# A scan's input in PSUM, one last layer fewer, and another start, in a hybrid scan and attention kernel on eight cores

### What is the reference?

```python
x = x + mamba(layernorm(x))      # in-projection to 2 x 256, 4 taps of convolution, scan over 16 states, gate, out-projection
x = x + ffn(layernorm(x))        # silu(w1 x) * (w2 x), gelu(h1 .), gelu(h2 .), w3; 128 -> 512 -> 512 -> 512 -> 128
x = x + attention(layernorm(x))  # keys and queries: only the first 16 tokens of a sequence; up to 3 rounds
x = x + ffn(layernorm(x))        # the same weights again

def step(h, ins):                                # the scan, for each token
    a_t, bx_t, c_t, xc_t = ins                   # a_t = exp(delta A), bx_t = delta B_in x
    h = a_t * h + bx_t
    return h, einsum('bds,bs->bd', h, c_t) + D_param * xc_t

for it in range(3):                              # the attention's rounds
    iter_out = step(qcur)
    diff = mean(abs(iter_out - prev))            # over all sequences: decides for all of them whether the rounds end
    brk = (diff < THRESH + FACTOR * diff) & (it > 0) & ~done
    attn_out = where(done, attn_out, iter_out)
    ...
```

### What does the change do?

- The product `u` goes into PSUM in place of the buffer U in SBUF: one half into bank 2, the other over the bank of B that it read. The scan reads it there and writes U. The banks of B and C change places with every step.
- T's last layer on the even core is gone. The attention's sum for the core's own sequence is written into the first 16 columns of half A's second-layer input, and A's second layer, which now takes four more PSUM banks, runs behind it. Each even core has its own sequence first among the four; the third round, the last product and the sum are done for that sequence alone.
- The taps come as one row of 4 KB in place of 512 KB, and TensorE spreads them over the partitions.
- The matrices come in two parts, and the feed-forward weights are asked for only when all four engines have entered their role's code. The role's number is the first load and is read ahead of the common units. The odd cores' first units stand right behind the branch and the rest is jumped to.
- All the engines' lists are in new orders.

```diff
 def u(h, p):
     dve.wait_ge(*E.after(f"{h}.B{p}"))
     dve.wait_ge(*made(f"{FRONT_OF[h]}.dx"))
+    if p:
+        dve.wait_ge(*V.after(f"{h}.scan{p - 1}"))
...
-    b = bank(1 + p % 2).rearrange("p (s t) -> p s t", s=2).unsqueeze(1).broadcast_to([P, DT, 2, N2])
-    ended(dve.tensor_tensor(U[:, (MIX[h].before + p) % NU, :, :, :], x, b, ALU.mult), h)
+    b = bank(b_bank(MIX[h].before + p)).rearrange("p (s t) -> p s t", s=2)
+    for d, to in enumerate((FIRST_INPUT, b)):
+        ended(dve.tensor_tensor(to, dx[:, d, :].unsqueeze(1).broadcast_to([P, 2, N2]), b, ALU.mult), h)

 def scan(h, p):
...
-    v = U[:, (MIX[h].before + p) % NU, d, s, :]
-    ended(dve.tensor_tensor_scan(v, A[:, (MIX[h].before + p) % NA, d, s, :], v, before, ALU.mult, ALU.add), h)
+    ended(dve.tensor_tensor_scan(U[:, g % NU, d, s, :], A[:, g % NA, d, s, :], inputs[:, s, :], before,
+                                 ALU.mult, ALU.add), h)

 def B_(h, p):
-    if p >= 2:
-        te.wait_ge(*V.after(f"{h}.u{p - 2}"))
+    if p:
+        te.wait_ge(*S.after(f"{h}.cc{p - 1}"))
 def C_(h, p):
     if p:
-        te.wait_ge(*S.after(f"{h}.cc{p - 1}"))
+        te.wait_ge(*V.after(f"{h}.scan{p - 1}"))

+A_WIDE = Ffn(memory_a, (6, 7), (4, 5))
+def ffn_first(q, f):
+    return A_WIDE if q == "A" and f == 1 else FFN[q]

 def fm(q, f):
+    if R.first and q == "A" and f == 1:
+        te.wait_ge(*V.after("T.xatt"))
 def xatt(_, k):
-    step(dve.scalar_tensor_tensor(FFN["T"].x1[:, :], p_q[:, 0:NT], col("ob"), spec, ALU.add, ALU.add))
+    step(dve.scalar_tensor_tensor(FFN("A", 1).x2[:, 0:EFF], p_q[:, 0:EFF], col("ob"), spec[:, 0:EFF], ALU.add, ALU.add))

+def batches(t):
+    return 1 if t == ROUNDS - 1 else NB

 def conv(_, k):
-    dve.wait_ge(taps_in, 16)
+    dve.wait_ge(*E.after("C.taps"))
+def taps_(_, k):
+    for half in range(2):
+        last = mm(bank(1 + half), one_col[0:1, 0:1].broadcast_to([1, P]), taps_row[0:1, half * H:(half + 1) * H])

 def _(sp):
+    sp.dma_start(role_sb[:, :], role).then_inc(role_in, 16)
     sp.dma_start(M[:, 0:P], mats[:, 0:P]).then_inc(ident_in, 16)
+    sp.dma_start(taps_row, taps).then_inc(taps_in, 16)
     sp.dma_start(x_extra[:, :], extra).then_inc(extra_in, 16)
-    sp.dma_start(role_sb[:, :], role).then_inc(role_in, 16)
...
-    sp.dma_start(WC[:, :, :].rearrange("p k n -> p (k n)"), taps).then_inc(taps_in, 16)
     sp.dma_start(x_own[:, :], own).then_inc(own_in, 16)
-    sp.dma_start(M[:, P:], mats[:, P:]).then_inc(mats_in, 16)
+    sp.dma_start(M[:, P:FRONT_MATS], mats[:, P:FRONT_MATS]).then_inc(mats_in, 16)
+    sp.wait_ge(arrived, 4)
     for k in range(WPARTS):
         sp.dma_start(staged[:, k * WPART:(k + 1) * WPART], fmats[:, k * WPART:(k + 1) * WPART]).then_inc(w_in_parts[k], 16)
+    sp.dma_start(M[:, FRONT_MATS:], mats[:, FRONT_MATS:]).then_inc(rest_in, 16)

+NEAR = {"pe": 3, "act": 2, "dve": 1, "pool": 1}
+def by_role(e, k, common, first, near, second):
+    e.wait_ge(role_in, 16)
+    is_first = e.to_reg(e.value_load(role_sb[0:1, 0:1]))
+    common()
+    e.br_eq(is_first, 0, on_true=f"near_{k}", on_false=f"__if_{k}_true")
+    with nc.body(f"near_{k}", valid_engines=[e.engine]):
+        near()
+        e.br(f"__if_{k}_false").branch_hint(ahead)
...
-    act.wait_ge(*ROLES[0].V.after("T.fres0"))
-    act.dma_start(specT, FFN["T"].x3[:, :]).then_inc(spec_stored, 16)
```

More of the change, by code:

```diff
@@ L50 @@
 WPART = NFMAT // WPARTS
-COMMON = {"pe": "", "act": "", "dve": "C.cent C.pick", "pool": "C.mean C.eps C.one"}
+FRONT_MATS = MAT_AT["w_dt"][1]
+COMMON = {"pe": "", "act": "", "dve": "C.cent", "pool": "C.mean C.eps C.one"}
 FIRST = {
     "pe": """
-S.cent C.warm4 M.cent S.var C.warm2 M.var S.px0 S.px1 C.warm6 M.px0 S.pz1 M.px1 S.xp S.pz0 M.pz0 M.pz1 S.dt0 S.dt1 C.warm1
-M.xp S.B M.dt0 M.dt1 C.warm4 N.px0 N.px1 S.C N.pz1 N.pz0 N.xp A.C0 N.dt0 A.B0 A.B1 S.sum A.C1 A.B2 A.C2 A.B3 N.dt1 S.out A.B4
-A.C3 S.fm0 A.sum0 S.fv0 A.B5 A.sum1 C.count A.C4 C.warm107 A.sum2 A.B6 S.vp1 S.vp0 A.B7 S.gp0 A.C5 S.gp1 C.warm104 A.C6 S.vp3
@@ new lines @@
+A.B4 S.fm0 N.dt1 N.dt0 A.C4 S.fv0 A.sum1 A.B5 A.C5 C.warm107 C.count A.B6 A.sum2 S.gp1 S.vp0 S.gp0 A.C6 S.vp1 A.sum3 A.B7 A.C7
+A.sum4 B.B0 C.warm104 B.C0 A.sum5 B.B1 S.gp3 S.gp2 A.sum6 B.C1 S.vp3 A.sum7 S.vp2 B.B2 B.C2 S.h0 B.B3 C.warm102 B.C3 A.out B.B4
+B.sum0 S.h2 S.h3 B.C4 B.B5 B.sum1 B.C5 S.hh0 B.sum2 B.B6 B.sum3 B.C6 S.hh3 S.hh2 A.fm0 B.B7 S.dn0 A.fv0 T.co B.sum4 T.vo B.C7
+B.sum5 T.ci B.sum6 T.vi B.sum7 A.gp1 A.vp1 T.k T.v A.vp0 T.q A.gp0 T.kk T.vv A.gp3 A.vp3 A.vp2 A.gp2 T.ck B.out T.vk B.fm0 T.vit
@@ L83 @@
+B.ge5 B.gt7 B.ge6 B.gt5 B.gt6 B.ge7 A.si5 A.si4 A.si7 A.si6 B.gg6 B.gg5 B.gg4 A.ge4 A.gt5 A.ge5 A.gt4 A.gt6 B.gg7 A.ge7 A.ge6
+A.gt7 A.gg5 A.gg4 A.gg6 A.gg7
 """,
     "dve": """
-C.conv S.norm C.wh0 M.norm C.wh2 C.wh3 S.bhi S.bdr S.blo C.wh1 S.re1 S.re0 C.aneg M.bhi M.bdr M.blo S.dl S.sd0 S.sd1 S.dx
-S.su1 S.su0 S.ss1 M.dl S.ss0 S.sg1 S.sg0 N.bdr N.bhi M.dx N.blo A.u0 C.some A.u1 A.scan0 S.y1 A.keep0 S.y0 A.u2 S.yz A.scan1
-A.u3 A.keep1 S.res A.scan2 A.u4 A.keep2 A.scan3 S.fn0 A.scan4 S.fh0 C.known A.keep3 S.fx0 A.u5 N.dl A.keep4 A.u6 A.scan5
@@ new lines @@
+M.blo S.su0 S.ss0 S.ss1 M.dl S.sg1 S.sg0 M.dx N.bhi A.u0 C.some A.scan0 S.y1 A.u1 A.keep0 S.y0 A.scan1 S.yz A.keep1 A.u2 N.blo
+A.scan2 S.res A.keep2 A.u3 N.bdr A.scan3 A.u4 A.keep3 A.scan4 S.fn0 A.u5 A.keep4 S.fh0 A.scan5 S.fx0 C.known A.u6 N.dl A.keep5
+A.scan6 S.mu0 A.u7 A.keep6 N.dx A.scan7 S.mu1 B.u0 A.keep7 S.hi1 B.scan0 S.lo1 S.hi0 B.u1 B.scan1 S.lo0 S.mu3 S.mu2 A.y1 B.u2
+A.y0 S.hi3 S.hi2 S.lo3 S.lo2 B.scan2 A.yz B.u3 B.scan3 S.ll1 S.ll0 B.u4 B.scan4 S.ll3 S.ll2 B.u5 A.res B.scan5 B.u6 B.scan6 B.u7
@@ new lines @@
+A.B0 A.B1 P.B0 N.px0 N.px1 P.B3 P.B2 A.C1 P.B4 P.B6 P.B5 P.B7 N.pz1 A.B2 P.B8 A.C2 N.xp N.pz0 P.B10 P.B9 A.B3 A.C3 P.B12 P.B11
+N.dt0 N.dt1 A.B4 A.C4 P.B15 P.B13 P.B14 A.B5 A.sum0 A.C5 A.sum1 A.B6 A.C6 A.sum2 A.B7 A.sum3 A.sum4 A.C7 B.B0 A.sum5 A.sum6 B.C0
+B.B1 A.sum7 B.C1 C.count C.warm105 B.B2 B.C2 B.B3 B.C3 B.B4 A.out C.warm102 B.C4 A.fm0 B.B5 B.sum0 A.fv0 B.sum1 B.sum2 B.C5 B.C6
+B.B6 B.B7 A.gp1 A.gp0 B.sum3 A.vp1 B.sum4 B.sum5 B.C7 B.sum6 A.vp0 A.vp3 A.gp3 A.vp2 A.gp2 B.sum7 A.h0 A.h3 B.out A.h2 B.fm0
@@ L124 @@
+B.dec7 B.cc5 B.cc6 A.si1 B.cc7 A.si0 A.si3 A.si2 A.ge1 A.gt0 A.ge3 A.gt1 A.ge0 A.gt3 A.gt2 B.fs0 A.ge2 B.fl0 B.fr0 A.gg0 A.gg1
+A.gg2 A.gg3 B.si1 B.si0 A.fs1 B.si3 B.si2 A.fl1 A.fr1 B.ge1 B.ge0 B.ge3 B.gt0 B.gt3 B.gt1 B.gt2 B.ge2 A.si5 A.si4 B.gg0 B.gg1
+B.gg2 B.gg3 A.si7 A.si6 B.fs1 B.fl1 B.fr1 A.ge6 A.gt5 A.gt4 A.ge4 A.gt6 A.ge5 A.ge7 A.gt7 B.si4 B.si5 B.si6 B.si7 B.ge5 B.ge4
+B.gt5 B.gt4 B.ge6 B.gt6 B.gt7 B.ge7 A.gg4 A.gg6 A.gg7 B.gg4 A.gg5 B.gg7 B.gg5 B.gg6
 """,
     "dve": """
-C.conv C.aneg P.norm C.wh0 C.wh1 C.wh3 M.norm C.wh2 P.bhi P.bdr P.blo P.re0 M.bdr M.bhi M.blo C.some P.re1 P.dl P.R1 P.R0
@@ new lines @@
+P.dx M.dx A.u0 P.acc1 C.some P.acc0 A.scan0 P.acc2 A.u1 P.acc3 P.acc4 A.scan1 P.acc6 P.acc5 A.keep1 A.keep0 P.V7 P.acc8 P.acc7
+A.u2 N.bhi A.scan2 P.acc10 N.bdr P.acc9 A.u3 N.blo P.acc11 A.scan3 P.acc12 A.keep2 P.V15 A.u4 P.acc15 P.acc14 P.acc13 A.keep3
+A.scan4 N.dl A.u5 A.keep4 A.scan5 N.dx A.u6 A.keep5 A.scan6 A.u7 A.keep6 A.scan7 B.u0 A.keep7 B.scan0 B.u1 B.scan1 A.y0 B.u2
+A.y1 B.scan2 A.yz B.u3 C.known B.scan3 A.res B.u4 B.scan4 B.u5 A.fn0 B.scan5 A.fh0 A.fx0 B.u6 B.scan6 B.u7 B.scan7 A.mu1 A.mu0
@@ L166, in of, with near_part, far_part @@
         return self.sems[piece]
+NEAR = {"pe": 3, "act": 2, "dve": 1, "pool": 1}
+def near_part(engine):
+    return SECOND[engine].split()[:NEAR[engine]]
+def far_part(engine):
+    return SECOND[engine].split()[NEAR[engine]:]
 def run(order, units):
@@ L173, in run, with hybrid_kernel @@
         units[stem](piece, k)
-def hybrid_kernel(nc, extra, own, mats, fmats, taps, w_x, cols, rep, role, outT, specT):
+def hybrid_kernel(nc, extra, own, mats, fmats, taps, w_x, cols, rep, role, outT):
     fp32, f32r, i32 = mybir.dt.float32, mybir.dt.float32r, mybir.dt.int32
@@ L226, in hybrid_kernel, with b_bank, c_bank @@
         PREFIX_BANKS = (0, 4, 5)
+        FIRST_INPUT = bank(2).rearrange("p (s t) -> p s t", s=2)
+        def b_bank(g):
+            return 1 if g % 2 == 0 else 3
+        def c_bank(g):
+            return 3 if g % 2 == 0 else 1
         class Front:
@@ L362, in hybrid_kernel @@
                 for e in ("pe", "act", "dve", "pool")}
+        arrived = sem("arrived_in_role")
         x_in = {"M": own_in, "P": extra_in, "S": extra_in}
-        SEVERAL = {"pe": {}, "act": {"E": DT, "dec": 2 * DT}, "dve": {"acc": DT, "scan": 2 * DT}, "pool": {"hist": DC - 1}}
+        SEVERAL = {"pe": {}, "act": {"E": DT, "dec": 2 * DT}, "dve": {"acc": DT, "u": DT, "scan": 2 * DT}, "pool": {"hist": DC - 1}}
         class Role:
             def __init__(self, first):
-                self.first, self.ffn = first, FFN if first else FFN_SECOND
+                self.first, self.ffn = first, ffn_first if first else ffn_second
                 own = FIRST if first else SECOND
@@ L381, in hybrid_kernel @@
```

(152 more changed lines are left out.)

237 lines of the change are left out of this document (118 added, 119 removed).

### What did one profiled run look like?

The page is one execution under the profiler, slowest core; times in us unless marked ns, Lnnn a source line. Parts: engine busy times, 40 slices in busy tenths (PEclk is TensorE's granted clock), DMA queues, the critical chain, the costliest instruction groups (busy, mean ns, idle before and its releaser), DMA issues.

```text
span 240.8 us, 3145 instructions; the slowest of 8 cores (235.5 to 240.8 us)
## 1 busy us (share of the span) xinstructions
PE 189.3 (79%) x1047; PEld 154.4 (64%) x1047; DVE 169.4 (70%) x306; ACT 141.2 (59%) x292; POOL 73.6 (31%) x50
## 2 busy tenths in 40 slices
PE   8499699494774489590957977799798998999990
PEld 7278577392453457350827646588486996999990
DVE  0225999879999999999898789642779517543300
ACT  2266587835358367734347685374769688588430
POOL 1134622006474647464274453506200000000000
PEclk9679859769598559856796598789999999689996
DMA  6992000000000000000000000000000000000001
GB/s 138 301 320 104 0 0 1 0 4 0 0 0 0 0 0 3 0 0 0 3 0 0 4 0 0 0 0 3 0 0 4 0 4 0 0 0 3 22 3 34
DMA packets 2118, 5.72 MB, mean 24 GB/s; under 512 B 370, under 2 KB 1010, under 8 KB 1970
## 3 DMA queue, kind: packets, MB, share of 16 engines
q1 hardware_dynamic: 1954, 5.44, 7.5%
q10 hardware_dynamic: 144, 0.03, 0.1%
HBM read 5.18 MB, written 0.29 MB: 23 GB/s over the span
## 4 chain that ended last, share of the span: by engine, by line
PE 32%; DVE 13%; ACT 5%; issue 3%; DVEq 0%; ACTq 0%
PE PS L1190 32%; DVE U L910 6%; ACT L570 2%; DVE one_role L1039 1%; DVE U L896 1%; DVE fa L993 1%; DVE one_role L1107 1%; DVE one_role L1115 0%; ACT one_role L744 0%; DVE fa L988 0%; ACT EP L705 0%; PE PS L1529 0%; ACT fa_t L705 0%; DVE fa_t L983 0%; DVE front L944 0%
## 5 line engine op out<-in xcount | busy, mean ns | idle before, releaser
L496 POOL TENSOR_TENSOR U<-U,cs 128x1024 f32<-128x1024 f32 x16 | 40.5, 2532 | 60.6 <-DVE carried L914 35.0
L570 ACT ACT_TABLE_LOAD x30 | 38.5, 1283 | 0.5
L665 ACT ACTIVATE A<-front,a_neg 128x256 f32<-128x256 f32 x64 | 27.1, 497 | 15.0 <-DVE U L910 14.8
L1190 PE MATMUL PS<-U,M 128*128 128x512 f32 x48 | 32.0, 790 | 2.7 <-POOL U L479 1.7
L910 DVE TENSOR_TENSOR_SCAN U<-A,U 128x256 f32<-128x256 f32 x32 | 33.5, 1104 | 0.0
L1190 PE MATMUL PS<-fa,WH 128*128 128x256 f32 x160 | 27.8, 324 | 3.3 <-DVE fa L977 3.3
L1190 PE MATMUL PS<-one_role_rounded,WH 128*128 128x64 f32 x160 | 23.1, 296 | 7.1 <-DVE one_role L983 4.1
L1190 PEld LDWEIGHTS PS<-one_role_rounded,WH 128*128 128x128 f32 x160 | 22.4, 216 | 8.3 <-DVE one_role L983 4.4
L1190 PEld LDWEIGHTS PS<-fa,WH 128*128 128x128 f32 x160 | 23.9, 221 | 5.4 <-DVE fa L977 4.1
L910 DVE TENSOR_TENSOR_SCAN U<-A,carried,U 128x256 f32<-128x256 f32 x32 | 26.7, 899 | 0.0
L1190 PE MATMUL PS<-front_rounded,pick 96*128 96x256 f32 x64 | 17.8, 392 | 6.8 <-DVE EP L939 3.6
(11 more groups left out here) (186 smaller groups left out, 323.3 us busy)
## 6 DMA issues: line engine op xcount, KB each, us to landing
U<-fmats SPq DMA_DIRECT2D x4, 640.0 KB, 12.7
M<-mats SPq DMA_DIRECT2D x1, 1064.0 KB, 8.9
WC<-taps SPq DMA_DIRECT2D x1, 512.0 KB, 5.5
x_extra<-extra SPq DMA_DIRECT2D x1, 256.0 KB, 2.8
x_own<-own SPq DMA_DIRECT2D x1, 256.0 KB, 5.9
outT<-EP SPq DMA_DIRECT2D x2, 128.0 KB, 1.8
w_in<-w_x SPq DMA_DIRECT2D x1, 128.0 KB, 4.7
t_rep<-rep SPq DMA_DIRECT2D x1, 128.0 KB, 14.5
```

The source lines that it names most:

```text
L496: ended(pool.tensor_tensor(u, u, c, ALU.mult), h)
L570: act.preload_act_table_set({"ln": "natural_log_exp_and_others", "silu": "silu_and_others", "gelu": "gelu_and_others"}[name])
L665: ended(act.activation(A[:, (MIX[h].before + p) % NA, d, s, :], FRONT[FRONT_OF[h]].dl[:, d, :], ACT.Exp, scale=a_neg[:, d, n:n + 1]), h)
L1190: return te.matmul(out, w, x, start=start, stop=stop, **kw)
```

### How long did it take before?

| | |
|---|---|
| time, median of 3 runs (range) | 242.47 us (242.32 to 245.86) |
| profiled execution, slowest core | span 240.8 us |
| even cores 0, 2, 4, 6 | 240.8, 239.7, 239.1, 240.3 us |
| odd cores 1, 3, 5, 7 | 237.0, 235.5, 237.3, 236.5 us |
| busy on core 0: PE, DVE, ACT, POOL | 189.3, 169.4, 141.2, 73.6 us |
| DVE busy on core 0, 60 to 100 us | 40.0 of 40 us |
| PE busy on core 0, 160 to 220 us | 55.2 of 60 us |
| DVE busy on core 1, 60 to 160 us | 99.8 of 100 us |
| scans (L910) on core 0 | 64, 60.2 us busy |
| taps of the convolution, broadcast by the host | 512 KB, landed 5.5 us after its issue |

### What was expected?

On the longer even cores, VectorE was taken to bound the scan stage and TensorE the stretch after it. The sum was 242.5 - 12 (scans) - 6 (attention's last layer) - 2 (start, third round, loads) = 222.5; predicted 222 us, 210 to 236.

### What happened to the run time?

New time over old: 0.866, so faster.

The changed kernel takes 209.97 us (median of 4 runs, 209.50 to 210.21) against 242.57 us of the kernel before in the same comparison: 0.866 of it, with a 95% interval of 0.865 to 0.868. (Executions in which one or two cores were disturbed are left out of this ratio and of the later times and ratios.) That is 32.6 us less, where 20.5 us were forecast; the time lies on the lower edge of the range, 0.03 us under it.

What follows compares the result with a forecast made beforehand.

Steps and rivals of the forecast that it cites:

- a clash with GpSimd's products over operands in SBUF: Scan stage: scans reading both inputs from SBUF stall up to 2.8 us beside GpSimd's 2.5 us products; PSUM input removes most.
- the term of the scans, sized at 12 us: Scan stage, even cores: most stalls go with the scan's input in PSUM, and 12 us reach the end.
- 15.4 us of stalls: Even core's 64 scans: 60.2 us less 32 scans at 0.675 and 32 at 0.726 us leaves 15.4 us of stalls.
- slower PSUM accesses: Scan stage: some 3 us of the stall time saved were expected to come back because PSUM is slower to access.
- the half that the forecast spoke of: Scan stage: the claim that half of what the scans cost is not scanning.
- the odd cores gain more: Scan stage, odd cores: 64 scans take 73.3 us, about 27 us over the median, so more to gain than on even cores.
- The 6 us for the attention's own last layer: TensorE, even cores: dropping this layer's 80 matmuls saves 9.4 us, counted as 6 because the joined layer's waits are less covered.
- The 2 us for the start and the smaller third round: Smaller third round, 508 KB less at the start and reordered loads: about 2 us together, an estimate.
- The way to the other side: Attention ends no sooner, wide layer takes 27 us against 24.6, scans lose 0.1 us each: about 249 us; slower 0.05.

### Why the direction was right, and why the sum fell short

**The main cause is the scan's input in PSUM.** With it alone put back in SBUF, and everything else as changed, the kernel takes 240.45 us instead of 209.97: 30.5 of the 32.6 us gained. The forecast read the 2.8 us scans as a clash with GpSimd's products over operands in SBUF. This held: with the input in SBUF but GpSimd's work beside the scans cut to a column, all scans of an odd core took 0.72 to 0.75 us, and with it whole they took up to 2.78; in PSUM none took over 0.75. The Trainium skill, page "SBUF — State Buffer", section "Who interferes with whom", says that a VectorE instruction with two inputs in SBUF contends with a GpSimd instruction that reads SBUF, and one with at most one such input, outside what the page calls the 2-port modes, does not; by that rule the stalls go, and the traces agree: 60.2 us of scans became 40.6 on an even core, and 73.3 became 42.5 on an odd one. With the input in PSUM alone, put into the kernel before, the scans were as short (40.5 and 42.6 us), but the time stayed at 1.02 of before, as told below: the gain needs the other parts of the change too.

**The step that failed is the term of the scans, sized at 12 us.** The forecast counted 15.4 us of stalls, took 3 us off for slower PSUM accesses, and expected 12 us to reach the end. It was worked out on an even core, because those were the longer ones. The stalls were larger than that: 19.6 us went on an even core, a third of its scans' time (not the half that the forecast spoke of, whose own 15.4 us are a quarter), and 30.7 us on an odd one. The 15.4 set busy time, in which records that overlap count once (60.2 us), against medians of whole records; the means of the groups before, 1.104 and 0.899 us, give 64.1 us for the 64 and so 19.3 us of stalls. And the even cores lost 47 us in all (240.8 to 193.7), so that the odd cores came to set the time. There VectorE had been busy for 99.8 of the 100 us from 60 to 160, and the scans' 30.7 us came through nearly whole: core 1 went from 237.0 to 202.8 us, and with the input put back in SBUF it ended at 237.1. The forecast said that the odd cores gain more, but kept the sum on the core that was longest before.

**The 3 us for slower PSUM accesses were not there.** The scans' medians went from 0.675 and 0.726 us to 0.660 and 0.722 on core 0; only the product ahead of them, split in two, took 1.4 us more in all (19.2 to 20.6).

**The 6 us for the attention's own last layer, now joined with half A's second layer, did not reach the end.** The even cores end at 191.5 to 197.9 us, the odd ones at 202.8 to 207.7. With 80 matmuls of 64 columns put back on the even cores, in groups of ten, these ended at 205 to 207 us and the kernel took 209.27 us, no more than 209.97. The load has the layer's matmuls and not its waits. On the even cores the work is worth what was counted or more (9.4 us by the rows of before, 11.4 us on core 0 here), and the layer behind the attention took 24.1 us, no more than the narrow one; it is off the path.

That does not make the other parts idle. Without the scans in PSUM they take some 20 us from the even cores (217 to 221 us) and nothing from the odd ones (237 to 238.5). The scans in PSUM alone, in orders changed only against locking, took 7 to 11 us from the odd cores and nothing from the even ones: the product waited 13.6 us on core 0 for the banks that B and C now share. The time is that of the longest core, so either alone leaves it near where it was: 240.45 us, and 1.02 of before.

**The 2 us for the start and the smaller third round come near the 2.1 us that the rest has left (32.6 - 30.5), but no run took them alone, so the agreement may be luck; and they hid a loss.** The first scan of core 1 came 4.1 us sooner (57.6 to 53.5). But the units that were put right behind the odd cores' branch hold back more than they bring: without them the first scan starts at 48.2 us and the kernel takes 203.57 us. In the traces of core 1 the feed-forward weights are asked for only when all engines have passed those units (12.79 us against 8.79), the first norm stands behind the split of those weights on VectorE (18.43 us against 14.90), and the products behind it ran partly at the lower clock (8.99 us against 7.14; with the units the granted clock was 0.50 from 16 to 20 us, without them 1.00). No run changed one of these alone. Over all executions the odd cores end at 205.2 us on average with those units and at 200.6 without. The forecast had one estimate for all of the start, the smaller third round and the loads, and did not look at what its loads wait for.

**The way to the other side did not happen.** It had the attention end no sooner, the layer behind it take 27 us and each scan 0.1 us slower, and put that at about 249 us; from the 242.5 us that the forecast's sum starts from, these terms make 251.3 (242.5 + 2.4 + 64 x 0.1). The attention's sum came 44.2 us sooner, the layer took 24.1 us, and the scans' medians did not rise.

### What carries over to other kernels?

Where an instruction shows two durations, a short median and a maximum some four times as long, look for the engine that runs beside it and for the memory that both read. Here moving one operand out of that memory ended the long ones; how much of that reached the end depended on the orders of the other engines. Work out a change core by core and say which core is the longest afterwards: a term that belongs to a core that is no longer the longest drops out of the sum. A load that waits for a counter is as late as the last unit ahead of that counter, so that units moved to the front can delay what they were to speed up.

### What did the runs show of the hardware?

A block of 80 matmuls of 64 columns on the same weights, behind a stretch at a granted clock of 1.00, ran at 0.50, that is 1.2 GHz, with TensorE busy throughout (0.216 us each); six of the eight groups of ten between other products took 1.20 to 1.28 us, 0.12 to 0.13 each, and the other two 2.17 and 2.54. Why the clock fell was not tried.

On core 1, TensorE's last unit behind the branch ended at 10.55 us and its next one started at 12.97, with 2.42 us put down to nothing that the profile shows. The Trainium skill, page "Runtime: NRT & Kernel Launch", section "Instruction fetch mechanics", says that a taken branch to a place that is not yet loaded has to fetch it first. No run here tells this from the other waits of the start.

The odd cores of the changed kernel ended either at 202 to 205 or at 207 to 208.4 us, at clocks of about 0.85 and 0.83, in changing places; the slowest of each execution sets the time. Between 125 and 144 us core 1 had a granted clock of 0.96 and core 3 one of 0.82, and core 3's last scan starts 2.3 us later. Why the clocks differ stays open.
